# Four GNN layers on eight cores: high halves first, bias rows by DMA, layer norms on GpSimd, and another order of the queues

## The chip, the cores and the metric

One Trainium2 chip, all eight of its cores. Every core runs the same program on four of the 32 graphs; nothing passes between cores. A core has TensorE (PE in the profile, with its weight loads as PEld), VectorE (DVE), ScalarE (ACT), GpSimd (POOL) and SyncE (SP, which here only issues DMAs). The time of a run is the device time of the slowest core in microseconds. Three runs of the kernel before took 145.89, 145.23 and 158.65 us; their median is 145.89 us.

## The reference, cut to what matters

```
h = max(layernorm(x), 0);  x = x + L0(h, adj, W_qk, W_v)          # x, adj: 32 x 256 x 256
h = max(layernorm(x), 0);  x = x + L1(h, adj, adj, Wq, bq, ..., Wo, bo)   # 8 heads of 32
h = max(layernorm(x), 0);  x = x + L2(h, adj, W, b)
h = max(layernorm(x), 0);  x = x + L3(h, adj, Wv, bv, aw, ab, Wk, bk)

L0: q,k = split(h @ W_qk.T); v = h @ W_v.T
    w = softmax over nodes of rowsum((q @ k.T / 8) * adj);  out = w * v
L1: q,k,v = h @ W.T + b; attn = softmax(q @ k.T * scale * 2 adj); out = (attn @ v) @ Wo.T + bo
L2: (adj @ (h @ W + b)) / rowsum(adj)
L3: Xw = h @ Wv + bv; e = leaky_relu(sj + si + ab); T = adj*exp(e) / rowsum
    H = h@Wk[0] + (T h)@Wk[1] + (T T h)@Wk[2] + sum of bk;  out = relu(H)
layernorm(x) = (x - mean) / sqrt(var + 1e-5), along the last axis
```

All inputs are float32. There are sixteen layer norms per core: four layers times four graphs.

## The kernel before, in words

A graph's x is 256 x 256, held as two row blocks of 128 partitions (index `r`, NT = 2); the contracted dimension is two blocks of 128 (index `k`, KT = 2). A large product is computed in a split form: each operand is stored as a rounded high half (index 0, type float32r) and a low half (index 1, the rest), and the product is the sum of three passes (high, high), (high, low), (low, high), for each `k`: six matmuls per output block (`split_product`, L863). The high half is made by ScalarE (steps named `..._hi`), the low half by a subtraction on VectorE or GpSimd (`..._lo`). Operands with node rows on partitions are turned by TensorE transposes (`turn`, L857).

The work is a list of steps per graph: `stats`, `moments`, `rstd`, `norm`, `turn`, `xt_hi`, `xt_lo` for layers 0, 1 and 3 (layer 2 needs no transpose and has `norm2_hi`, `norm2_lo`), then products, then the residual add. Layer 1 has, for each of 8 heads, `scores`, `masked`, `neg`, `probs`, `probs_turn`, `turned`, then `context`, the scaling and `x2_mm`. The table `DUE` gives each step of each graph a due time, and every engine's queue is the list of its own steps in the order of these times (`steps_in_order`, L120); the times set nothing but this order. `FIRST_BANK` says which of the 8 PSUM banks a product uses; TensorE waits for the last reader of a bank before it claims it (`claim`, L844). `ON` says which engine does a step where several could: V, A or P for VectorE, ScalarE, GpSimd, one letter for each graph (or half or head). `FILL` and `WARM` are numbers of matmuls without use, ahead of the first data.

A layer norm: VectorE makes the statistics (`bn_stats`, L712), aggregates them (L717) and adds EPS to the variance with a tensor_scalar on 128 x 2 (L720). GpSimd raises it to -0.5 (`rstd`, L435, tensor_tensor with `pow`). The normalisation is two tensor_scalar of 128 x 256 with a mean and a rstd per partition (L724, subtract then multiply), all sixteen times on VectorE. GpSimd's other steps are `neg` (L417, the negated row maximum, which the exponentials of ScalarE wait for), `inv_wide` (L423), `c_hi` and `c_lo` (L427, L350), `adj_hi` and `adj_lo` (L454, L353), some weight splits (`split_lo`, L347), and some biases (`add_row`, L365) and products of layer 3 (L356, L359).

The bias rows of layers 1, 2 and 3 are wanted on all 128 partitions. ScalarE's queue loads b_o, b2 and the three rows of b_k to a few partitions; the step `rows_mm` (L896) spreads them by products with a column of ones: L902 for b_o, L904 for W_o times b_v in the same accumulation, L906 for b2, L907 for the sum of b_k. ScalarE copies the results out (`rows_sb`, L522).

## Time and profile before

| | us |
|---|---|
| median of three runs | 145.89 |
| the profiled execution, by its own time | 146.54 |
| span of its slowest core (core 2), first to last instruction | 144.7 |
| spans of the other seven cores | 141.8 to 143.1 |
| busy on core 2: PE / PEld | 133.4 / 120.5 |
| busy on core 2: DVE / ACT / POOL | 127.3 / 92.9 / 56.7 |
| chain that ended last: PE / DVE / DMA / issue | 62% / 19% / 6% / 6% |

Busy time is the union of an engine's instructions. Matmuls are pipelined and their ends are modelled, so how fast TensorE really goes is read from the starts of consecutive matmuls, not from its busy time. "Idle before" is the time in which the engine did nothing just ahead of a group, and the name behind it is what ended most of it. The chain is followed back from the last instruction, at each step to what released it. PEclk is the granted clock of TensorE as a share of full speed.

### The profile page before, as it was taken

The numbers are of one execution on the slowest core, as the hardware profiler recorded it, in microseconds if no ns is written. First come the engines' busy times: TensorE is split into PE (matmuls) and PEld (weight loads), VectorE is DVE, ScalarE is ACT, GpSimd is POOL, SyncE is SP. The second block draws the span as 40 slices with busy tenths as digits, with TensorE's granted clock in tenths as the row PEclk, the third lists the DMA queues.
The fourth block names the chain that finished last, engine by engine and source line by source line (L and its number), as shares of the span: only waits on it lengthen the run. The fifth ranks groups of instructions, "written<-read, shape, count | busy, mean of one in ns | idle before, by whom it ended". The sixth has DMA issues, their size and how long they took to land.

```text
span 144.7 us, 3615 instructions; the slowest of 8 cores (141.8 to 144.7 us)
## 1 busy us (share of the span) xinstructions
PE 133.4 (92%) x1224; PEld 120.5 (83%) x1224; DVE 127.3 (88%) x440; ACT 92.9 (64%) x259; POOL 56.7 (39%) x101
## 2 busy tenths in 40 slices
PE   5989699999999989999998899989999999999890
PEld 5979599978999977976865769966999999999780
DVE  2773999899999999989989999999999869999893
ACT  0362754644549999999999799974323966827030
POOL 2211415902410083537495689735403071440300
PEclk9999959999999999999999999999999999999999
DMA  4659980000000000000000000000000000002212
GB/s 137 168 162 317 284 271 11 0 0 0 5 2 0 5 2 0 5 2 0 5 2 0 7 0 0 5 0 0 5 0 0 0 7 0 0 0 77 72 52 93
DMA packets 6503, 6.13 MB, mean 42 GB/s; under 512 B 587, under 2 KB 6486, under 8 KB 6486
## 3 DMA queue, kind: packets, MB, share of 16 engines
q1 hardware_dynamic: 6320, 5.90, 13.0%
q8 instruction: 10, 0.16, 0.5%
q14 instruction: 7, 0.06, 0.1%
q10 hardware_dynamic: 166, 0.01, 0.1%
HBM read 4.86 MB, written 1.05 MB: 41 GB/s over the span
## 4 chain that ended last, share of the span: by engine, by line
PE 62%; DVE 19%; DMA 6%; issue 6%; SPq 2%; ACT 2%; POOL 0%; DVEq 0%
PE work L866 35%; PE work L860 10%; DMA x_even<-in_x 6%; PE work L971 5%; PE work L987 4%; DVE heads L788 3%; PE work L944 2%; DVE stats L712 2%; DVE spare L724 1%; PE work L881 1%; DVE spare L834 1%; DVE w_q L347 1%; DVE spare L627 1%; DVE x_even L839 1%; DVE rows L365 1%
## 5 line engine op out<-in xcount | busy, mean ns | idle before, releaser
L548 ACT ACTIVATE heads<-heads,s_neg 128x256 f32<-128x256 f32 x64 | 31.8, 503 | 0.0
L435 POOL TENSOR_TENSOR rstd<-var_eps,half 128x2 f32<-128x2 f32 x16 | 11.7, 731 | 33.2 <-DVE var_eps L720 32.8
L788 DVE CUSTOM_DVE_ANT_0 heads<-work,adj_n 128x256 f32<-128x256 f32 x64 | 23.1, 418 | 1.5 <-PE work L987 0.8
L866 PE MATMUL work<-w_h,xt_hl 128*128 128x256 f32 (+1 forms) x144 | 18.8, 284 | 0.0
L860 PE MATMUL work<-ident,heads 128*128 128x128 f32 x128 | 17.6, 277 | 0.3 <-DVE s_top L788 0.2
L866 PEld LDWEIGHTS work<-w_h,xt_hl 128*128 128x128 f32 x144 | 17.8, 189 | 0.0
L860 PEld LDWEIGHTS work<-ident,heads 128*128 128x128 f32 x128 | 13.9, 140 | 3.4 <-issue 1.8
L866 PE MATMUL work<-w_v,xt_hl 128*128 128x384 f32 (+1 forms) x96 | 16.0, 318 | 0.5 <-DVE w_v L693 0.5
L866 PEld LDWEIGHTS work<-w_v,xt_hl 128*128 128x128 f32 x96 | 14.5, 193 | 0.7 <-DVE w_v L693 0.7
L866 PE MATMUL work<-left_hl,right_hl 128*128 128x258 f32 (+1 forms) x96 | 12.7, 285 | 0.7 <-DVE right_hl L359 0.6
L417 POOL TENSOR_SCALAR s_neg<-s_top 128x2 f32<-128x2 f32 x32 | 7.3, 231 | 14.7 <-DVE s_top L788 14.6
L866 PEld LDWEIGHTS work<-left_hl,right_hl 128*128 128x128 f32 x96 | 11.8, 189 | 1.2 <-issue 1.1
L553 ACT ACTIVATE heads<-work 128x512 f32<-128x512 f32 x22 | 12.2, 594 | 0.4 <-PE work L860 0.3
L548 ACT ACTIVATION_READ_ACCUMULATOR heads<-heads,s_neg 128x1 f32 x64 | 12.4, 195 | 0.0
L724 DVE TENSOR_SCALAR spare<-x_odd,moments,rstd 128x256 f32<-128x256 f32 x24 | 10.2, 468 | 0.6 <-POOL rstd L435 0.6
L514 ACT ACTIVATE xt_hl<-work 128x512 fp32r<-128x512 f32 x12 | 7.2, 596 | 4.5 <-PE work L860 4.5
L971 PE MATMUL work<-right_hl,left_hl 32*128 32x256 f32 x192 | 7.9, 292 | 1.4 <-ACT heads L553 0.6
L712 DVE BATCH_NORM_STATS2 stats<-x_odd 128x6 f32<-128x256 f32 x24 | 9.0, 415 | 0.1
L971 PEld LDWEIGHTS work<-right_hl,left_hl 32*128 32x128 f32 x192 | 6.4, 183 | 3.2 <-issue 2.3
L987 PE MATMUL work<-heads,v_heads 128*32 128x256 f32 x128 | 8.6, 385 | 0.3 <-issue 0.3
L729 DVE SCALAR_TENSOR_TENSOR xt_hl<-work,xt_hl 128x512 fp32r<-128x512 f32 x12 | 8.2, 682 | 0.4 <-ACT xt_hl L514 0.4
L860 PE MATMUL work<-ident,spare 128*128 128x128 f32 x48 | 7.4, 278 | 0.2
(143 smaller groups left out, 303.3 us busy)
## 6 DMA issues: line engine op xcount, KB each, us to landing
x_even<-in_x SPq DMA_DIRECT2D x4, 256.0 KB, 5.2
adj_n<-in_adj SPq DMA_DIRECT2D x4, 256.0 KB, 7.9
out_x<-x_even SPq DMA_DIRECT2D x8, 128.0 KB, 1.9
heads<-in_L_gnn_Wk SPq DMA_DIRECT2D x3, 256.0 KB, 8.6
heads<-in_L_gnn_W_v SPq DMA_DIRECT2D x1, 256.0 KB, 5.4
heads<-in_L_gnn_Wq SPq DMA_DIRECT2D x1, 256.0 KB, 8.8
heads<-in_L_gnn_Wv SPq DMA_DIRECT2D x1, 256.0 KB, 7.7
heads<-in_L_gnn_Wo SPq DMA_DIRECT2D x1, 256.0 KB, 8.9
```

Source lines behind the costliest of these rows:

```text
L417: nc.gpsimd.tensor_scalar(s_neg[:, n], s_top[:, n], -1.0, None, ALU.mult).then_inc(s_neg_top, 1)
L435: nc.gpsimd.tensor_tensor(rstd[:, g, layer], var_eps[:, g, layer], half[:, :], ALU.pow).then_inc(s_rstd, 1)
L548: last = nc.scalar.activation(at, at, ACT.Exp, bias=s_neg[:, n, r:r + 1], accum_out=p_sum[:, n // HG, r, n % HG:n % HG + 1])
L553: nc.scalar.activation(heads[:, n % HEAD_RING], whole("probs_turn", n), ACT.Copy).then_inc(s_on[step, "A"], 1)
L712: last = nc.vector.bn_stats(stats[:, g, r], x_in(layer, g)[:, r])
L724: last = nc.vector.tensor_scalar(x_norm(g)[:, r, :], x_in(layer, g)[:, r, :], moments[:, g, layer, r, 0:1], rstd[:, g, layer, r:r + 1], AL ...
L729: nc.vector.scalar_tensor_tensor(out=flat(xt_hl[:, g, 1]), in0=whole(f"turn{layer}", g), scalar=0.0, in1=flat(xt_hl[:, g, 0]).bitcast(F32) ...
L788: last = nc.vector.tensor_tensor_reduce(heads[:, slot, r * N:(r + 1) * N], whole("scores", n)[:, r * N:(r + 1) * N], adj_n[:, g, r, :], SC ...
L860: last = nc.tensor.transpose(dst[:, k * 256 + r * P:k * 256 + (r + 1) * P], src(r, k), ident[:, :])
L866: last = nc.tensor.matmul(dst, lhs(p, k), rhs(q, k), start=n == 0, stop=n == len(passes) - 1)
L971: last = nc.tensor.matmul(whole(step, at)[:, r * N:(r + 1) * N], left_hl[rows_at, g, p, t, r * P:(r + 1) * P], right_hl[rows_at, g, q, t, ...
L987: last = nc.tensor.matmul(context_ps(n)[j * HD:(j + 1) * HD], v_heads[:, g, k, h * HD:(h + 1) * HD], heads[:, at % HEAD_RING, k * N:(k + 1 ...
```

## The change

It has six parts.

1. **Passes.** In `split_product` the passes that need only the high half of the operand made last come first, then a wait for the low half, then the rest. The product starts on the semaphore of the `_hi` step. Products that own two banks (`v0_mm`, `xw2_mm`, `y1_mm`) do the early passes of both row blocks before the wait. The number of matmuls is the same.
2. **Bias rows.** `rows_mm` becomes `bo_mm`, which holds L904's two products alone. b_o, b2 and the three rows of b_k come by five DMAs on SP's queue (`load_rows`, behind the last weight), each broadcast to 128 partitions. VectorE adds b_o to the product (`bo_sum`), GpSimd adds up the rows of b_k (`bk_sum`). The three small loads on ScalarE's queue and `rows_sb` go.
3. **Norms.** By `ON`, twelve of the sixteen normalisations are done by GpSimd (norm0 for graphs 0 and 3, norm1 for all, norm2 and norm3 for graphs 0 to 2), as (x + (-mean)) * rstd. GpSimd makes the negated mean first, a tensor_scalar on 128 x 2 behind `rstd`.
4. **Small forms.** The variance plus EPS is a tensor_reduce over a pair (variance, EPS); `w_prob` gets an accumulating output; `neg` on GpSimd has two operations, times -1 and times 1.
5. **Who does what.** Other letters in `ON`, shown below.
6. **Order.** New `DUE` and `FIRST_BANK` throughout; WARM 12 to 10, FILL 3 and 5 to 2 and 3. The two tables are left out below; the order of the steps that matter is told in the prediction.

```diff
-WARM = 12
+WARM = 10
...
 ON = {
-    "norm0": "VVVV", "adj_t": "AAAA", "split_lo": "-VPVVPPPP", "norm1": "VVVV", "x1_bias": "VPVV", "v1": "AAAV",
-    "turned": "AAAAVVVAAAVAAVAVVAVVAAAAAAVAAAAA", "adj_hi": "PPPP", "adj_lo": "PPPP", "inv_rows": "VAAAVVAA",
-    "c_hi": "PPPPPPPP", "c_lo": "PPPPPPPP", "x2_bias": "PPPV", "norm2": "VVVV", "norm3": "VVVV", "xw1": "AAAA",
-    "alpha": "VPPV", "alpha_lo": "PVVV", "xw0": "AAVA", "xw0_bias": "VPPV", "y1_lo": "VVVV",
+    "norm0": "PVVP", "adj_t": "AAAA", "split_lo": "-PVPPPVPV", "norm1": "PPPP", "x1_bias": "PPPP", "v1": "AAAA",
+    "adj_hi": "PPPP", "adj_lo": "PPPP", "turned": "AVVVAAAVVVAVVAAVVAVAAVAAVAAAVAAV", "inv_rows": "VAAVAAAA",
+    "c_hi": "PAPPPPAA", "c_lo": "PPPPPPVP", "x2_bias": "PPPP", "norm2": "PPPV", "norm3": "PPPV", "xw1": "VVVV",
+    "alpha": "PPPV", "alpha_lo": "PVPP", "xw0": "AVAA", "xw0_bias": "VVPV", "y1_lo": "PPVV",
 }
 FILL = {
-    ("turn0", 0): 3, ("turn0", 1): 5,
+    ("turn0", 0): 2, ("turn0", 1): 3,
 }
...
+                if step == "load_rows":
+                    sp.dma_start(bias_row(BO), b_o1.rearrange("(o n) -> o n", o=1).broadcast_to([P, D])).then_inc(s_bo_in, 16)
+                    sp.dma_start(bias_row(B2), b2.rearrange("(o n) -> o n", o=1).broadcast_to([P, D])).then_inc(s_b2_in, 16)
+                    sp.dma_start(bias_row(BK), b_k3[0:1].broadcast_to([P, D])).then_inc(s_bk_in, 16)
+                    for k in range(1, HOPS):
+                        sp.dma_start(bk_more[:, k - 1], b_k3[k:k + 1].broadcast_to([P, D])).then_inc(s_bk_in, 16)
...
+                if step == "bk_sum":
+                    pool.wait_ge(s_bk_in, 16 * HOPS)
+                    nc.gpsimd.tensor_tensor(bias_row(BK), bias_row(BK), bk_more[:, 0], ALU.add).then_inc(s_bk_pair, 1)
+                    pool.wait_ge(s_bk_pair, 1)
+                    nc.gpsimd.tensor_tensor(bias_row(BK), bias_row(BK), bk_more[:, 1], ALU.add).then_inc(s_bk_row, 1)
                 if step == "neg":
                     pool.wait_ge(s_masked, n + 1)
-                    nc.gpsimd.tensor_scalar(s_neg[:, n], s_top[:, n], -1.0, None, ALU.mult).then_inc(s_neg_top, 1)
+                    nc.gpsimd.tensor_scalar(s_neg[:, n], s_top[:, n], -1.0, 1.0, ALU.mult, ALU.mult).then_inc(s_neg_top, 1)
...
+                        if ON[f"norm{layer}"][g] == "P":
+                            nc.gpsimd.tensor_scalar(less_mean[:, g, layer], moments[:, g, layer, :, 0], -1.0, 1.0, ALU.mult, ALU.mult)\
+                                .then_inc(s_less_mean, 1)
+                    if step == f"norm{layer}":
+                        pool.wait_ge(s_rstd, nth_rstd[layer, g])
+                        pool.wait_ge(s_less_mean, nth_less_mean[layer, g])
+                        for r in range(NT):
+                            last = nc.gpsimd.tensor_scalar(x_norm(g)[:, r, :], x_in(layer, g)[:, r, :], less_mean[:, g, layer, r:r + 1],
+                                                           rstd[:, g, layer, r:r + 1], ALU.add, ALU.mult)
+                        last.then_inc(s_on[step, "P"], 1)
...
+                if step == "bo_sum":
+                    dve.wait_ge(s_bo_in, 16)
+                    dve.wait_ge(s_bo_ps, 1)
+                    nc.vector.tensor_tensor(bias_row(BO), whole("bo_mm", 0)[:, 0:D], bias_row(BO), ALU.add).then_inc(s_bo_row, 1)
...
-                        nc.vector.tensor_scalar(var_eps[:, g, layer], moments[:, g, layer, :, 1], EPS, None, ALU.add).then_inc(s_var, 1)
+                        nc.vector.tensor_reduce(var_eps[:, g, layer], moments[:, g, layer, :, 1:3], AX_X, ALU.add).then_inc(s_var, 1)
...
-                    nc.vector.tensor_scalar(w_prob[:, g], w_e[:, g], w_sum[:, g, 1:2], None, ALU.mult).then_inc(s_w_prob, 1)
+                    nc.vector.tensor_scalar(w_prob[:, g], w_e[:, g], w_sum[:, g, 1:2], None, ALU.mult, ALU.add, w_total[:, g:g + 1])\
+                        .then_inc(s_w_prob, 1)
...
+            def in_parts(late):
+
                 passes = [(k, p, q) for k in range(KT) for p, q in ((0, 0), (0, 1), (1, 0))]
+                return ([x for x in passes if not x[late]], [x for x in passes if x[late]])
...
+            def split_product(dst, lhs, rhs, late, low_half):
+
+                soon, later = in_parts(late)
+                multiply(dst, lhs, rhs, soon, True, False)
+                low_half()
+                return multiply(dst, lhs, rhs, later, False, True)
+
+            def by_rows(dst, xt, w, low_half):
+                for r in range(NT):
+                    last = split_product(dst[:, r], lambda p, k: xt[:, p, k, r * P:(r + 1) * P], lambda q, k: w[:, q, k, :],
+                                         LEFT, low_half if r == 0 else lambda: None)
                 return last
...
+            def by_rows_two_banks(dst, xt, w, low_half):
+
+                soon, later = in_parts(LEFT)
+                for passes in (soon, later):
+                    if passes is later:
+                        low_half()
+                    for r in range(NT):
+                        last = multiply(dst[:, r], lambda p, k: xt[:, p, k, r * P:(r + 1) * P], lambda q, k: w[:, q, k, :],
+                                        passes, passes is soon, passes is later)
                 return last
...
                 if step == "y1_mm":
                     pe.wait_ge(s_xw2, g + 1)
-                    hold(pe, "alpha_lo", g)
-                    by_rows(banks(step, g, D + 2), right_hl[:, g], left_hl[:, g]).then_inc(s_y2_ps, 1)
+                    pe.wait_ge(s_alpha_hi, g + 1)
+                    by_rows_two_banks(banks(step, g, D + 2), right_hl[:, g], left_hl[:, g], lambda: hold(pe, "alpha_lo", g)).then_inc(s_y2_ps, 1)
```

## Rows read from the trace of the kernel before

**Rows 1.** Cores: span, mean granted TensorE clock; one undisturbed and the slowest.

```profile
core 1: 142.9 us, clock 1.000
core 2: 144.7 us, clock 0.988
```

**Rows 2.** Stretches: length, busy (xcount) of each engine, PEclk, DMA share, GB/s.

```profile
18.35:50.00 31.65, 31.65 (x250) 29.83 (x250) 29.80 (x108) 19.77 (x57) 9.91 (x13) 0.95 0.10 32
50.00:70.00 20.00, 19.17 (x249) 15.92 (x247) 18.86 (x83) 18.96 (x64) 10.68 (x26) 1.00 0.01 2
70.00:98.00 28.00, 25.71 (x290) 20.53 (x292) 27.17 (x105) 25.91 (x87) 19.01 (x37) 1.00 0.01 2
98.00:122.00 24.00, 23.78 (x207) 22.86 (x200) 21.20 (x59) 11.76 (x24) 8.69 (x11) 1.00 0.01 2
```

**Rows 3.** Stretches of the load stage, columns as in group 2.

```profile
15.00:20.00 5.00, 3.57 (x24) 3.05 (x23) 4.93 (x18) 2.52 (x6) 1.99 (x2) 0.85 1.00 293
20.00:25.00 5.00, 5.00 (x31) 4.84 (x31) 4.71 (x15) 3.16 (x9) 1.48 (x2) 0.80 0.24 81
```

**Rows 4.** Waits of TensorE from 18.35 us on: total, times, longest.

```profile
PE work L881 <- DVE near_inv L738: 1.3, 1, 1.3
PE work L866 <- DVE right_hl L359: 0.6, 1, 0.6
```

**Rows 5.** Timeline of TensorE around the bias rows: start, us, group.

```profile
30.78 0.69 PE L902 MATMUL work<-spare,ones 1*128 1x256 f32 x2
31.40 1.13 PE L904 MATMUL work<-heads,cols 128*128 128x256 f32 x4
...
33.52 0.39 PE L866 MATMUL work<-xt_hl,w_q 128*128 128x256 f32 x1
```

**Rows 6.** Groups of VectorE: busy and mean ns of one, idle before.

```profile
L365 DVE TENSOR_TENSOR x_even<-x_odd,bias_rows 128x512 f32<-128x512 f32 x4 | 2.7, 678 | 0.0
L724 DVE TENSOR_SCALAR spare<-x_odd,moments,rstd 128x256 f32<-128x256 f32 x24 | 10.2, 468 | 0.6 <-POOL rstd L435 0.6
L720 DVE TENSOR_SCALAR var_eps<-moments 128x2 f32<-128x2 f32 x16 | 4.1, 256 | 0.5
L749 DVE TENSOR_SCALAR w_prob<-w_e,w_sum 128x2 f32<-128x2 f32 x4 | 2.3, 580 | 0.1
```

**Rows 7.** Timeline of the early stage: a normalisation, two weight splits, a small step.

```profile
14.77 0.73 DVE L724 TENSOR_SCALAR spare<-x_even,moments,rstd 128x256 f32<-128x256 f32 x2 [0.80 <-POOL rstd L435]
...
15.34 1.30 POOL L347 TENSOR_TENSOR w_k<-heads,w_k 128x512 fp32r<-128x512 f32 x1 [0.60 <-ACT w_k L497]
15.42 1.76 DVE L347 TENSOR_TENSOR w_q<-heads,w_q 128x512 fp32r<-128x512 f32 x1
...
26.29 0.95 DVE L720 TENSOR_SCALAR var_eps<-moments 128x2 f32<-128x2 f32 x1
```

**Rows 8.** Timeline in layer 2: a normalisation on VectorE and a bias on GpSimd.

```profile
92.24 1.69 DVE L724 TENSOR_SCALAR spare<-x_odd,moments,rstd 128x256 f32<-128x256 f32 x2
...
92.46 1.31 POOL L365 TENSOR_TENSOR x_even<-x_odd,bias_rows 128x512 f32<-128x512 f32 x1 [0.53 <-DVE x_odd L803]
```

**Rows 9.** Groups of GpSimd, columns as in group 6.

```profile
L435 POOL TENSOR_TENSOR rstd<-var_eps,half 128x2 f32<-128x2 f32 x16 | 11.7, 731 | 33.2 <-DVE var_eps L720 32.8
L417 POOL TENSOR_SCALAR s_neg<-s_top 128x2 f32<-128x2 f32 x32 | 7.3, 231 | 14.7 <-DVE s_top L788 14.6
L350 POOL TENSOR_TENSOR left_hl<-rows,left_hl 128x256 fp32r<-128x256 f32 x8 | 5.6, 705 | 0.3
L365 POOL TENSOR_TENSOR x_even<-x_odd,bias_rows 128x512 f32<-128x512 f32 x4 | 5.2, 1289 | 1.7 <-DVE x_odd L803 1.7
L427 POOL CAST left_hl<-rows 128x256 fp32r<-128x256 f32 x8 | 3.3, 412 | 2.1 <-DVE rows L798 1.9
```

**Rows 10.** Timeline, another graph: low half on VectorE, rstd on GpSimd.

```profile
111.23 0.68 DVE L761 SCALAR_TENSOR_TENSOR xt_hl<-spare,xt_hl 128x512 fp32r<-128x512 f32 x1
111.40 1.06 POOL L435 TENSOR_TENSOR rstd<-var_eps,half 128x2 f32<-128x2 f32 x1 [2.23 <-DVE var_eps L720]
```

More of the change, by code:

```diff
@@ L154, in on_scalar, with on_gpsimd @@
     return name[:-1] == "shift" and ON["norm" + name[-1]][g] == "A"
+def on_gpsimd(step):
+    _, name, g, _ = step
+    return name[:-1] == "rstd" and ON["norm" + name[-1]][g] == "P"
 def uses_before(plan):
@@ L183, in graph_layers_kernel @@
     nth_shift = nth([s for s in PLAN if on_scalar(s)], "shift")
+    nth_less_mean = nth([s for s in PLAN if on_gpsimd(s)], "rstd")
     BANK_BEFORE = uses_before(PLAN)
@@ L652, in _ @@
                 if step == "inv_rows":
+                    if g == 2:
+                        dve.wait_ge(s_bk_row, 1)
                     dve.wait_ge(s_inv_ps, n + 1)
@@ L869, in by_rows @@
-            def by_rows(dst, xt, w):
-                for r in range(NT):
-                    last = split_product(dst[:, r], lambda p, k: xt[:, p, k, r * P:(r + 1) * P], lambda q, k: w[:, q, k, :])
-                return last
-            def by_cols(dst, xt, w):
-                for f in range(KT):
-                    last = split_product(dst[:, f], lambda p, k: w[:, p, k, f * P:(f + 1) * P], lambda q, k: xt[:, q, k, :])
+                    op = nc.tensor.matmul(dst, lhs(p, k), rhs(q, k), start=first and n == 0, stop=last and n == len(passes) - 1)
@@ new lines, in by_cols @@
+            def by_cols(dst, xt, w, late, low_half):
+                for f in range(KT):
+                    last = split_product(dst[:, f], lambda p, k: w[:, p, k, f * P:(f + 1) * P], lambda q, k: xt[:, q, k, :],
+                                         late, low_half if f == 0 else lambda: None)
+                return last
+            def by_rows_two_banks(dst, xt, w, low_half):
[6 more added lines that the diff above has]
+                                        passes, passes is soon, passes is later)
```

212 lines of the change are left out of this document (114 added, 98 removed), and 51 rows, old and new, of tables (DUE, FIRST_BANK).

## The prediction

> **What bounds the kernel now.** I read the views from the whole to the part. The cores come first: core 1 took 142.9 us at full clock, core 2 took 144.7 us at a mean of 0.988 [rows 1]. A run is as long as its slowest core, so some 1.8 us of the profiled run belong to one core. The stretches say which engine has no time left. From 18.35 us to 50 TensorE is busy without a gap (31.65 of 31.65), from 98 to 122 in 23.78 of 24; between them it idles 0.83 us of 20 and 2.29 us of 28, 3.1 together [rows 2]. VectorE is nearly as full all the way (18.86 of 20, 27.17 of 28). ScalarE is full from 50 to 98 and has room after that. GpSimd has room except from 70 to 98, where it is busy 19.01 us of 28. So this is a TensorE kernel fed by a VectorE without slack: the time is what TensorE does, plus its idle time, plus a load stage and a tail. In the load stage core 2 had a second loss: granted clock 0.85 and 0.80 in 15 to 20 and 20 to 25 us [rows 3], a part of it at the lower level (1.2 GHz), worth 0.15 x 5 + 0.20 x 5 = 1.75 us. TensorE was busy 3.57 us of 5 as it fell. Its waits have few long entries: 1.3 us for the first graph's attention column, 0.6 us for a low half of layer 3 [rows 4].
>
> **The sum** is made against the profiled execution's own 146.54 us, of which the span is 144.7; 1.8 us lie around it. The median of the runs, 145.89, is 0.9956 of it.
>
> Bias rows. TensorE's full stretch holds 30.78 to 33.52 us for them, 2.74 us; L904 with its 1.13 us stays [rows 5]. Minus 1.6, on the path because TensorE has no gap there. The copies on ScalarE and its three small loads go as well, and free nothing that is waited for. Five broadcast loads stand on SP's queue behind the last weight and ahead of nothing but the stores, which come 100 us later; the DMA engines are at 0.24 in 20 to 25 us [rows 3]. They must land before `bo_sum`, about 26 us by its place behind the second graph's x1; I bound them between nothing and 1 us and take nothing, since the engines are free by then. If they were late, all of VectorE's queue behind `bo_sum` would stand.
>
> High halves first. No matmul goes. What goes is a wait for a low half: 0.6 us at the last graph's `y1_mm` [rows 4], now covered by its eight early matmuls. Minus 0.6. The others are covered already by other products in TensorE's queue, so I count them as nothing; with the cover gone each would cost up to a two-input pass of VectorE, 0.68 [rows 6].
>
> VectorE's load. Twelve pairs of norm at 0.73 [rows 7] go: 8.8. By `ON` four x-bias steps go, two `alpha_lo`, two `y1_lo`, one `alpha`, one `v1`, one half-size `inv_rows`: ten at 0.68 [rows 6] and one at 0.4, 7.2. What comes is five `turned`, four `xw1`, one `xw0_bias` at the same 0.68 and two half-size ones (`c_lo`, `bo_sum`): 7.6. Net 8.4 less. The small forms add to it: `w_prob` takes 0.580 and `var_eps` 0.256 on the mean for two elements [rows 6], one of these 0.95 [rows 7] just while GpSimd worked, so that the other fifteen average 0.21. If the new forms never wait for GpSimd, that is 16 x 0.05 + 4 x 0.37 = 2.3. VectorE loses some 10.7 us of 127. It is not on the path itself; it can give back TensorE's idle 3.1 us between 50 and 98, between nothing and all. ScalarE is as full there and loses only a few evacuations, so I take 60%: minus 1.9. What is late next is then ScalarE's exponentials.
>
> Here a page and a row differ. A normalisation pair, 512 elements in each partition, took 0.73 [rows 7], no less than a two-input addition of 512 with its 0.68 [rows 6]. By the Trainium skill (VectorE: DVE Perf Modes, "Mode 2×_2P"), a float32 tensor_scalar from SBUF to SBUF runs at two elements a cycle; with the skill's 58 + FD/Accel cycles (same page, section on the TRN2 errata) an estimate is 0.39 for a pair. By that only 4.7 of the 8.8 would go, the relief would be 7, and a smaller share of the idle time (I would say 1.4) would come back: 142.5 in place of 142.0. I go by the row.
>
> Early stage. The 1.3 us wait [rows 4] comes from a weight split on VectorE that took 1.76 where such a pass takes 0.68, with GpSimd on another split from 15.34 on [rows 7]. The change gives this split to GpSimd, and puts the next graph's statistics ahead of `w_own`. But GpSimd's split now comes up just as VectorE starts norm0 of graph 2 (14.77), and what that means is in [rows 8]: a norm pair took 1.69 beside a GpSimd bias that ended at the same time. So between nothing and minus 1.3; I take minus 0.4. The clock loss of 1.75 us [rows 3] may go with the wait, or stay, or come a second time, since there are fewer matmuls without use and norm0 of graph 0 ends later. Bounds minus 1.75 and plus 1.75, taken as nothing.
>
> GpSimd's norm. The trace has no GpSimd tensor_scalar of 128 x 256. The one-input cast of that size took 412 ns, the two-input subtraction 705 [rows 9]; two halves are 0.82 to 1.41. It has one tensor input, so I take it near the cast, 1.0. The negated mean is like `neg`, 0.23. Against VectorE's 0.73 each norm comes 0.5 us later. Twelve of them and the rest of `ON` (four x-biases, an `alpha`, two `alpha_lo`, two `y1_lo` and the two of `bk_sum`, less three `c_hi`, a `c_lo` and an `xw0_bias`) add 14.8 + 9.7 = 24.5 us to GpSimd's 56.7, which leaves it idle for over 40%. Behind each norm in its queue stand `neg` steps, for which ScalarE's exponentials wait, and the next graph's `rstd`. With four graphs in flight most of the 0.5 lies beside other work; cover fails at graph changes in layers 2 and 3. Between nothing and 12 x 0.9; taken as plus 0.6. The rest of the order I cost at nothing: it moves steps within queues, covered by TensorE's backlog.
>
> Sum: -1.6 - 0.6 - 1.9 - 0.4 + 0.6 = -3.9, so 142.6 in the profile's terms and, times 0.9956, **142.0 us**, 2.7% less.
>
> **Rivals.**
>
> *GpSimd becomes the bound in 70 to 98 us* (slower). It has 19.0 us of 28 there [rows 2]. By the new order five norms with their negated means come in, and three `c_hi` and one `c_lo` leave (1.9): at 1.25 a norm 23.3 us, at the two-input price 25.3. If GpSimd also waits for VectorE, as `rstd` did with 1.06 in place of 0.73 beside a two-input subtraction [rows 9, 10], 0.35 on each of ten halves makes 28.8: more than the stretch. Then norms of layers 2 and 3 reach TensorE 1.7 us late each (1.41 + 0.23 + 0.7 against 0.73, rounded up), four of the six uncovered: +6.8. With bias rows and low half still gained: 146.54 - 2.2 + 6.8 = 151.1, times 0.9956, 150.5. It decides from about 1.6 us for a norm pair, waits included. For it: GpSimd is fullest there, and [rows 8] shows one engine stopping the other. The Trainium skill says this twice (SBUF — State Buffer, "SBUF: two separate sides": the shared port pair is held for the whole instruction; GPSIMD Engine Reference, "Engine selection": elementwise work goes to VectorE, one-input work is roughly at line rate). The trace agrees on the stopping: 1.69 against 0.73. Against it: far fewer VectorE instructions of the kind that was stopped are left, eight norm halves for thirty-two. Chance 0.14.
>
> *The idle time forms anew.* Between 50 and 98 ScalarE is full as well (18.96 of 20, 25.91 of 28) [rows 2]; VectorE's relief then buys nothing, the early collision repeats, and +0.6 for GpSimd eats the low half. Only the bias rows stay: 146.54 - 1.6, times 0.9956, 144.3. Chance 0.22.
>
> *Everything comes.* All idle time between 50 and 98, the early wait and the clock loss go: 146.54 - 1.6 - 0.6 - 3.1 - 1.3 - 1.75 = 138.2, times 0.9956, 137.6. Against it: one undisturbed core is at 142.9, so it takes all eight without a loss. Chance 0.10.
>
> The forecast has 0.54, with a range of its own of 139.5 to 144.
>
> **The numbers.** A measurement of this kernel tells about 2% from no change: 143.0 and 148.8 are the marks. Below 143.0: 0.42 of the forecast's 0.54 and all of the third rival, 0.52. Between: 0.12, the second rival's 0.22, and a tail of the first, 0.02: 0.36. Above: 0.12. Range 138 to 147.5 leaves out half of the third rival and most of the first.
>
> **What would show it.** TensorE between turn1 of graph 0 and the first q or k product: only L904's four matmuls and the ones of `dots_mm`. VectorE's busy time near 116, GpSimd's near 81. GpSimd's norm half at 0.41 to 0.55; at 0.7 or more the first rival gains. `var_eps` and `w_prob` with no case over 0.3. No wait for an `alpha_lo`. TensorE's idle time between the first graph's scores and the last context under 2 us; if it is over 3 with ScalarE as releaser, the second rival holds; over 6 with GpSimd's norm as releaser in layers 2 and 3, the first. Wrong at the root I would be if TensorE's own work is longer in the new order, or if a bias load holds VectorE's queue.

## The result, and the profile after

Four runs of the changed kernel took 143.19, 140.14, 140.36 and 142.24 us, median **141.30 us**, beside 145.64 us for the kernel before on the same chip. By medians that is 4.3 us less. The ratio is 0.9644 with a 95% interval of 0.9604 to 0.9683: 3.6% less, 5.2 us. The forecast was 142.0 us in a range of 138 to 147.5. The same kernel in six later runs, on the chip of the last batch of experiments, gave 142.03 us beside 145.58, 3.6 us less by medians (ratio 0.964, 0.9551 to 0.973). Every kernel has some executions that are some per cent longer while some cores show a lower clock, so the ratios compare only the undisturbed (fast) runs, here two of the four and two of the six, and the medians all runs.

The profiled execution took 143.19 us. Its cores, by span and mean granted clock (all but cores 4 to 6):

```profile
core 0: 136.3 us, clock 1.000
core 1: 141.4 us, clock 0.975
core 2: 138.9 us, clock 0.993
core 3: 137.0 us, clock 0.988
...
core 7: 139.4 us, clock 0.988
```

Against [rows 1], the core at full clock went from 142.9 to 136.3 us, 6.6 less; but the slowest went only from 144.7 to 141.4. So two things have to be explained: why an undisturbed core is over 6 us shorter, and why so few cores are undisturbed. I use two numbers for them from here on. The first is the **full-clock span**: the median span of all cores, in all runs of a kernel, whose mean clock is at least 0.999. It is 142.0 to 142.3 us for the kernel before (in three batches) and 136.35 and 136.1 us for the changed one, 5.9 us less. For kernels with few such cores I add where a straight line through all cores' spans against their clocks stands at full clock. Spans of full-clock cores of one kernel scatter over 2 us or more, so a few tenths between two kernels say nothing. The second is the **mean clock** of all cores in all runs: 0.9916 to 0.9966 before, 0.9937 and 0.9924 after.

Busy time by engine on the profiled core (core 1), and the granted clock in 40 slices:

```profile
PE 129.5 (92%) x1208; PEld 119.7 (85%) x1208; DVE 117.2 (83%) x422; ACT 90.1 (64%) x253; POOL 81.5 (58%) x143
...
PEclk9996599999999999999999999999999999999999
```

DVE fell from 127.3 to 117.2 us and POOL rose from 56.7 to 81.5. On the full-clock cores (before core 1, after core 0) PE's busy time went from 132.3 to 127.8: 2.0 of that are the six bias products and 1.2 ten matmuls without use fewer at the start; the remaining 1.3 lies in no single group. The rest of the 6.6 is 2.1 less time without work for TensorE. It comes from 50 to 98 us. The stretches of core 0, columns as in [rows 2]:

```profile
18.35:50.00 31.65, 30.72 (x302) 28.60 (x301) 29.04 (x122) 23.50 (x73) 21.94 (x34) 1.00 0.19 33
50.00:70.00 20.00, 19.29 (x234) 16.24 (x233) 19.14 (x78) 19.09 (x68) 12.06 (x31) 1.00 0.01 2
70.00:98.00 28.00, 28.00 (x301) 24.79 (x300) 25.46 (x96) 22.09 (x69) 22.72 (x45) 1.00 0.01 2
98.00:122.00 24.00, 23.20 (x195) 22.82 (x195) 21.41 (x54) 12.74 (x24) 13.96 (x14) 1.00 0.04 12
```

TensorE idles 0.7 us in 50 to 98 where it idled 3.1, with not one gap from 70 to 98. Apart from 1.7 us at the start for the identity matrix that GpSimd makes, its waits on core 0 are all short, the long ones of [rows 4] are gone, and core 1 adds one of another kind. Total, times, longest, first three lines from core 0, the last from core 1:

```profile
PE work L1047 <- DVE s_top L826: 0.7, 1, 0.7
PE work L1020 <- ACT qk L551: 0.6, 1, 0.6
PE work L898 <- POOL spare L467: 0.4, 1, 0.4
...
PE work L898 <- DMA adj_n<-in_adj: 3.4, 1, 3.4
```

The groups of the new forms on core 0, columns as in [rows 6]:

```profile
L459 POOL TENSOR_TENSOR rstd<-var_eps,half 128x2 f32<-128x2 f32 x16 | 12.4, 777 | 14.3 <-DVE var_eps L757 14.2
L467 POOL TENSOR_SCALAR spare<-x_odd,less_mean,rstd 128x256 f32<-128x256 f32 x20 | 11.4, 581 | 0.9 <-POOL less_mean L461 0.9
L441 POOL TENSOR_SCALAR s_neg<-s_top 128x2 f32<-128x2 f32 x32 | 6.0, 192 | 11.6 <-DVE s_top L826 11.6
L461 POOL TENSOR_SCALAR less_mean<-moments 128x2 f32<-128x2 f32 x12 | 2.8, 232 | 0.0
L757 DVE TENSOR_REDUCE var_eps<-moments 128x2 f32<-128x4 f32 x16 | 2.5, 157 | 0.6
L786 DVE TENSOR_SCALAR_CACHE_REDUCE w_prob<-w_e,w_sum 128x2 f32<-128x2 f32 x4 | 0.9, 216 | 0.1
```

A norm pair costs GpSimd 2 x 0.581 = 1.16 us, near the 1.0 of the forecast (the four halves from `x_even` took 0.66 each). `var_eps` takes 157 ns in place of 256 and `w_prob` 216, with a read of its accumulator of 83, in place of 580 [rows 6]. Those two are of the slow core 2; core 1 before, at full clock, had 207 and 472.

### The profile page after: what moved, and what is told of

It is laid out like the page before. It is cut to its first block, busy times and chain, and to the rows that moved or that the text cites. A ratio compares the mean times of both kernels' runs of the same rounds, so it can differ in the third digit from the quotient of the medians.

```text
span 141.4 us, 3633 instructions; the slowest of 8 cores (136.3 to 141.4 us)
## 1 busy us (share of the span) xinstructions
PE 129.5 (92%) x1208; PEld 119.7 (85%) x1208; DVE 117.2 (83%) x422; ACT 90.1 (64%) x253; POOL 81.5 (58%) x143
## 4 chain that ended last, share of the span: by engine, by line
PE 77%; DVE 10%; DMA 7%; issue 2%; SPq 1%; DVEq 0%
PE work L908 44%; PE work L898 15%; DMA adj_n<-in_adj 7%; PE work L1063 6%; PE work L1047 5%; PE work L1020 2%; DVE x_even L877 1%; PE work L1070 1%; DVE spare L761 1%; PE work L943 1%; DVE spare L872 1%; DVE rows L377 1%; DVE xt_hl L766 1%; DVE spare L656 1%; DVE heads L826 1%
## 5 line engine op out<-in xcount | busy, mean ns | idle before, releaser
L826 DVE CUSTOM_DVE_ANT_0 heads<-work,adj_n 128x256 f32<-128x256 f32 x64 | 23.6, 418 | 1.2 <-PE work L1047 0.8
L459 POOL TENSOR_TENSOR rstd<-var_eps,half 128x2 f32<-128x2 f32 x16 | 12.9, 805 | 17.3 <-DVE var_eps L757 17.2
L908 PE MATMUL work<-w_v,xt_hl 128*128 128x384 f32 (+1 forms) x96 | 17.6, 338 | 0.0
L908 PEld LDWEIGHTS work<-w_v,xt_hl 128*128 128x128 f32 x96 | 16.2, 208 | 0.0
L441 POOL TENSOR_SCALAR s_neg<-s_top 128x2 f32<-128x2 f32 x32 | 5.9, 191 | 10.9 <-DVE s_top L826 10.8
L467 POOL TENSOR_SCALAR spare<-x_odd,less_mean,rstd 128x256 f32<-128x256 f32 x20 | 11.3, 576 | 0.9 <-POOL less_mean L461 0.9
L377 POOL TENSOR_TENSOR x_even<-x_odd,bias_rows 128x512 f32<-128x512 f32 x8 | 10.3, 1286 | 2.2 <-DVE x_odd L841 1.5
L579 ACT ACTIVATE heads<-work 128x512 f32<-128x512 f32 x17 | 9.4, 589 | 1.0 <-PE work L898 1.0
L681 DVE COPY heads<-work 128x512 f32<-128x512 f32 x15 | 9.9, 677 | 0.2
```

Of the source, the lines that this page charges most:

```text
L377: return e.tensor_tensor(dst, src, bias_row(n).unsqueeze(1).broadcast_to([P, NT, D]), ALU.add)
L459: nc.gpsimd.tensor_tensor(rstd[:, g, layer], var_eps[:, g, layer], half[:, :], ALU.pow).then_inc(s_rstd, 1)
L467: last = nc.gpsimd.tensor_scalar(x_norm(g)[:, r, :], x_in(layer, g)[:, r, :], less_mean[:, g, layer, r:r + 1], rstd[:, g, layer, r:r + 1], ...
L579: nc.scalar.activation(heads[:, n % HEAD_RING], whole("probs_turn", n), ACT.Copy).then_inc(s_on[step, "A"], 1)
L681: nc.vector.tensor_copy(heads[:, n % HEAD_RING], whole("probs_turn", n)).then_inc(s_on[step, "V"], 1)
L826: last = nc.vector.tensor_tensor_reduce(heads[:, slot, r * N:(r + 1) * N], whole("scores", n)[:, r * N:(r + 1) * N], adj_n[:, g, r, :], SC ...
```

## The experiments

Eleven kernels and the changed one once more ran, in three batches of four, each batch on one chip beside the kernel before. The first four and `b_norm` take the parts one by one into the kernel before, in its old order; the names with a_ start from the changed kernel.

**b_bias: the bias rows alone.** The kernel before with `bo_mm`, the broadcast loads, `bo_sum` and `bk_sum`; passes, forms, norms and order as before.

```diff
-    ... "rows_mm": (2701,), ... "rows_sb": (2946,), ...
+    ... "load_rows": (969,), "bo_mm": (2701,), ... "bo_sum": (2946,), "bk_sum": (3280,), ...
```

> The kernel before with the bias rows alone changed: five broadcast loads behind the last weight, the product of W_o and b_v, bo_sum and bk_sum; everything else, order included, as before. Theory of the sum (TensorE has no gap there): 1.6 us less than before, ratio 0.989. Rival (what goes only makes room for a wait, since VectorE is as full): ratio 0.997 to 1.0. Third possibility, the loads hold VectorE's queue at bo_sum: over 1.0.

Measured: 148.41 us, ratio 1.0155 (1.0074 to 1.0236): longer, and whether by 2% is open. The full-clock span is 141.7 us, only 0.5 below the kernel before (142.2 in this batch), and the mean clock fell from 0.9956 to 0.9906. The profile shows where: on seven of eight cores the granted clock halves between 25 and 31 us. Core 0, which stayed whole there, and core 3 (columns as in [rows 2]):

```profile
25.00:28.00 3.00, 3.00 (x22) 3.00 (x22) 2.46 (x12) 0.61 (x2) 1.94 (x2) 1.00 0.17 55
28.00:31.00 3.00, 2.27 (x16) 1.81 (x15) 2.90 (x13) 1.62 (x5) 0.00 (x0) 1.00 0.00 0
```

```profile
25.00:28.00 3.00, 3.00 (x21) 3.00 (x20) 1.64 (x9) 3.00 (x8) 3.00 (x4) 0.63 0.08 25
28.00:31.00 3.00, 3.00 (x15) 3.00 (x16) 0.80 (x8) 0.11 (x1) 1.60 (x2) 0.50 0.00 0
```

The spans were 142.0 us for core 0 and 147.5 for core 3. Core 0 also shows where the saved time went, at the place of the products removed (start, us):

```profile
28.64 1.04 PE L936 MATMUL work<-heads,cols 128*128 128x256 f32 x4
30.41 1.66 PE L902 MATMUL work<-xt_hl,w_q 128*128 128x256 f32 x12 [0.73 <-DVE xt_hl L765]
```

Four of the six removed products had stood between L904's four and the first q product [rows 5] and had covered VectorE's low half of layer 1; without them TensorE waits 0.73 us for it. That is half of the 1.5 us that are missing between the 2.0 of the products and the 0.5 of the span; the other half has no single wait. Taking 2 us of TensorE's work away shortened an undisturbed core by a third of what I had counted, and the clock fell more often. On five of the seven cores that lost it, TensorE had just waited 0.4 to 2.5 us for ScalarE, at 24 to 25.5 us, which no core of the kernel before does; the other two fell without such a wait. No core's VectorE waited for the loads at `bo_sum`, so it was not the third possibility that made the kernel longer.

**b_hi: the passes alone.** The kernel before with the new `split_product`, its callers and their waits.

```diff
+            def split_product(dst, lhs, rhs, late, low_half):
+                soon, later = in_parts(late)
+                multiply(dst, lhs, rhs, soon, True, False)
+                low_half()
+                return multiply(dst, lhs, rhs, later, False, True)
```

> The kernel before with the passes of high halves first alone; order, bias rows and norms as before. Theory of the sum: only the one wait of 0.6 us for the last alpha_lo goes, ratio 0.996. Rival (low halves set TensorE's pace in more places than the waits show, since the time of VectorE that they take is shifted): 1.5 to 2.5 us less, ratio 0.983 to 0.99.

Measured: 147.33 us (144.38 to 148.37), no usable ratio; full-clock span 141.6, 0.6 below before; mean clock 0.9909. Inconclusive in time. On the seven full-clock cores it is what the forecast's term said; the line through all cores stands at 141.0, 1.3 below the 142.25 of before. The wait for the last `alpha_lo` is gone, but TensorE's idle time in 50 to 98 us, where the forecast put nothing, is also smaller: 2.0 to 2.6 us by core, where the kernel before has 2.7 to 3.2.

**b_forms: the small forms alone.** The kernel before with the three other instructions.

```diff
-  nc.vector.tensor_scalar(var_eps[...], moments[:, g, layer, :, 1], EPS, None, ALU.add)
+  nc.vector.tensor_reduce(var_eps[...], moments[:, g, layer, :, 1:3], AX_X, ALU.add)
-  nc.vector.tensor_scalar(w_prob[:, g], w_e[:, g], w_sum[:, g, 1:2], None, ALU.mult)
+  nc.vector.tensor_scalar(w_prob[:, g], w_e[:, g], w_sum[:, g, 1:2], None, ALU.mult, ALU.add, w_total[:, g:g + 1])
-  nc.gpsimd.tensor_scalar(s_neg[:, n], s_top[:, n], -1.0, None, ALU.mult)
+  nc.gpsimd.tensor_scalar(s_neg[:, n], s_top[:, n], -1.0, 1.0, ALU.mult, ALU.mult)
```

> The kernel before with the small forms alone: variance plus EPS as a reduction, w_prob with an accumulating output, neg with two operations. Theory of the sum: VectorE is relieved of 2.3 us and gives back a part of TensorE's idle time, 0.4 us less, ratio 0.997. Rival (waits for GpSimd at these small steps set the early stage): 1.5 us less, ratio 0.99.

Measured: 144.34 us, ratio 0.9864 (0.9778 to 0.995). The full-clock span is 141.4, 0.8 less, and in this kernel the clock hardly ever falls (mean 0.9986): the profiled cores lay between 140.8 and 141.5 us, seven of them at 1.000. It is the only part that pays by itself: of the 2.0 us of the ratio 0.8 are on full-clock cores, the rest goes with a clock that stays up. TensorE's idle time in 50 to 98 us is 2.0 to 2.3 by core.

**b_three: these three together, old order.** The changed kernel's code with all tables of before (`DUE`, `FIRST_BANK`, `ON`, `FILL`, `WARM`, so that all norms are on VectorE) and the steps of the bias rows where b_bias has them.

```diff
-WARM = 10
+WARM = 12
...
-    ("turn0", 0): 2, ("turn0", 1): 3,
+    ("turn0", 0): 3, ("turn0", 1): 5,
```

> The kernel before with bias rows, passes and small forms together; norms on VectorE, its order and its engine letters as before. If the three add up by the sum: 2.6 us less, ratio 0.982, and the remaining 2.6 us of the whole change's 5.2 are its norms, letters and order. Rival (the order and the norms are what counts): ratio 0.99 or more. Rival the other way (they are all there is to it): ratio 0.965 to 0.97.

Measured over ten runs: 147.28 us, ratio 1.0057 (1.0007 to 1.0107). Full-clock span 141.4, 0.8 less (a line through all cores' spans against their clocks gives 140.7 at full clock, so 0.8 to 1.5), mean clock 0.9876. The single gains of 0.5, 0.6 and 0.8 do not quite add up, and the clock takes all of them back. As the first rival of the expectation had it, the rest of the 5.9 is in the norms and the order.

**b_norm: b_three plus twelve norms on GpSimd, old order.**

```diff
-    "norm0": "VVVV", ... "norm1": "VVVV", ... "norm2": "VVVV", "norm3": "VVVV",
+    "norm0": "PVVP", ... "norm1": "PPPP", ... "norm2": "PPPV", "norm3": "PPPV",
```

> The order and the other letters of the kernel before, with bias rows, passes and small forms of the change, and the twelve normalisations on GpSimd. Load theory: 2 us less than the same without them (140.7 to 141.4 us for a core at full clock), so cores at full clock near 139. Rival (the gain needs the order that was made for it: in the old one each norm comes late for TensorE): no gain, cores at full clock at 141 or above.

Measured over ten runs: 147.27 us, ratio 0.9962 (0.9892 to 1.0032); full-clock span 141.1, 0.3 less than b_three (by the line 141.0, 0.3 more: no difference that can be told); mean clock 0.9873. This is the run that tells most about VectorE's relief. Core 6 of both, first b_three, then b_norm:

```profile
50.00:70.00 20.00, 19.42 (x249) 16.36 (x242) 18.96 (x78) 18.91 (x68) 9.89 (x27) 1.00 0.01 2
70.00:98.00 28.00, 27.03 (x284) 21.45 (x283) 27.07 (x103) 23.86 (x78) 19.20 (x39) 1.00 0.01 2
```

```profile
50.00:70.00 20.00, 19.20 (x246) 16.31 (x250) 18.32 (x77) 19.02 (x67) 10.60 (x29) 1.00 0.01 2
70.00:98.00 28.00, 27.09 (x300) 21.80 (x294) 24.58 (x97) 24.60 (x81) 23.77 (x50) 1.00 0.01 2
```

VectorE's busy time in 50 to 98 us went from 46.03 to 42.90, and TensorE's idle time from 1.55 to 1.71 (over all cores 1.6 to 2.2 in b_three, 1.7 to 2.2 in b_norm). In the old order VectorE's relief buys nothing there; and about a third of the idle 3.1 of before had already gone in b_three, with every norm on VectorE.

**a_norm_v: the changed kernel with all norms on VectorE.** The reverse edit of b_norm's, in the new order.

```diff
-    "norm0": "PVVP", ... "norm1": "PPPP", ... "norm2": "PPPV", "norm3": "PPPV",
+    "norm0": "VVVV", ... "norm1": "VVVV", ... "norm2": "VVVV", "norm3": "VVVV",
```

> The changed kernel with all sixteen normalisations back on VectorE, at the same places of its order. Load theory (VectorE's relief is what gives TensorE its idle time back): VectorE has 8.8 us more, 1.9 us of TensorE's 3.1 us of idle time come back, 142.2 us where the changed kernel has 140.3, and the idle time between 50 and 95 us is seen again. Rival (the new order alone does it, VectorE's room is not needed): 140 to 140.7. Third (a norm on GpSimd costs more in latency than it relieves): under 140.

Measured: 148.81 us, ratio 1.0109 (0.997 to 1.0247), full-clock span 141.3, **5.0 more** than the changed kernel, where the load theory had 1.9; mean clock 0.9848. Core 5, at full clock:

```profile
18.35:50.00 31.65, 29.33 (x279) 27.60 (x278) 30.91 (x124) 21.80 (x65) 17.75 (x24) 1.00 0.26 39
50.00:70.00 20.00, 19.07 (x238) 15.08 (x236) 18.97 (x78) 18.63 (x65) 9.03 (x23) 1.00 0.01 2
70.00:98.00 28.00, 25.80 (x277) 22.04 (x275) 27.43 (x100) 22.36 (x74) 17.66 (x34) 1.00 0.01 2
```

and among its waits (total, times, longest):

```profile
PE work L898 <- DVE spare L761: 1.5, 4, 0.6
PE work L898 <- DVE xt_hl L766: 1.1, 2, 0.6
```

TensorE's idle time is back at 3.1 in 50 to 98 (0.93 + 2.20) and 1.4 larger in 18.35 to 50, with VectorE full (30.91 of 31.65) and named by the waits for a normalised x and a low half. So the same twelve norms are worth 0.3 at most in the one order and 5.0 in the other. The new order was made for norms on GpSimd; that its 141.3 is the best that norms on VectorE could give is not shown.

**a_low_first: the changed kernel with the old passes and waits.**

```diff
-                low_half()
-                return multiply(dst, lhs, rhs, later, False, True)
+            def split_product(dst, lhs, rhs):
...
-                    pe.wait_ge(s_xt_hi[1], g + 1)
+                    pe.wait_ge(s_xt[1], g + 1)
```

> The changed kernel with the passes and waits as before: every product waits for the low half first. In the old order the passes alone took some 0.6 to 1 us off a core at full clock. Theory: the new order counts on them in the same few places, 1.0 us more than the changed kernel. Rival (the new order puts products right behind the high halves everywhere, so that each of some thirty split products waits up to 0.68 us more): 3 us or more.

Measured: 146.70 us in five runs (143.0 to 147.55), no usable ratio; full-clock span 139.25, **2.9 more**; mean clock 0.9874. Up to the last context product core 1 of this kernel ran with core 0 of the changed one (92.4 us and 92.2), and its last matmul began at 135.1 us and 132.2: all 2.9 lie in layers 2 and 3, where product waits for product. TensorE's waits there, from 92.4 us on:

```profile
PE work L904 <- DVE xt_hl L766: 0.9, 2, 0.6
PE work L904 <- POOL right_hl L371: 0.6, 1, 0.6
PE work L904 <- DVE left_hl L374: 0.5, 1, 0.5
PE work L904 <- DVE xt_hl L799: 0.3, 1, 0.3
```

All five are for low halves, of x, `alpha` and `y1`, 2.3 us together; core 0 of the changed kernel has none of them and 0.8 us of other waits in that stretch. So some 1.5 of the 2.9 is seen in waits, and the rest has no single one.

**a_old_forms: the changed kernel with the three old small forms.** The diff is b_forms' read backwards.

> The changed kernel with the old small forms (tensor_scalar for the variance and w_prob, neg with one operation). GpSimd is now busy 81 us instead of 57, so that a small step of VectorE meets it more often: by the port theory the old var_eps waits on the mean up to 0.3 us, each wait standing in the chain of a norm, and the kernel takes 1 to 2 us more. Rival (VectorE has room now, small waits are covered): at most 0.3 us more.

Measured: 143.59 us, ratio 0.97 (0.9565 to 0.9836); full-clock span 137.8, **1.4 more**; mean clock 0.9871. The groups of the profiled core go back up, though not all the way to [rows 6]:

```profile
L757 DVE TENSOR_SCALAR var_eps<-moments 128x2 f32<-128x2 f32 x16 | 3.7, 228 | 0.6
L786 DVE TENSOR_SCALAR w_prob<-w_e,w_sum 128x2 f32<-128x2 f32 x4 | 1.2, 304 | 0.1
```

On core 5, at full clock, the two groups are at 306 and 431 ns. There the loss lies ahead of the first scores, which begin at 35.9 us instead of 34.8, and which wait 0.7 us for a low half of VectorE. I read it as small steps that are late and hold the chain to that low half; the trace shows the wait, not the chain. Core 5 also waits 1.6 us for GpSimd's first norm at 7 us, but that is not the forms': cores of the changed kernel wait up to 1.2 us there and two of a_both, with the new forms, 1.5 and 1.6.

**a_subtract: GpSimd's norm in VectorE's form.** The changed kernel without the negated mean: GpSimd subtracts the mean and multiplies.

```diff
-   nc.gpsimd.tensor_scalar(less_mean[...], moments[...], -1.0, 1.0, ALU.mult, ALU.mult)
-   ... x_in(layer, g)[:, r, :], less_mean[:, g, layer, r:r + 1], rstd[...], ALU.add, ALU.mult)
+   ... x_in(layer, g)[:, r, :], moments[:, g, layer, r, 0:1], rstd[...], ALU.subtract, ALU.mult)
```

> The changed kernel with GpSimd's norm in the form that VectorE uses (subtract the mean, then multiply), without the negated mean. If the form is as fast (0.55 us a half): 0.2 us less in each norm's chain and in GpSimd's queue, time equal or 0.3 us less. Rival (GpSimd subtracts slowly, which is why it has another form): halves of 0.8 us or more, and since the new order counts on these norms, 2 us or more longer.

Measured: 147.91 us, ratio 1.0156 (1.0103 to 1.0209), longer than before and 5.9 us longer than the changed kernel beside it. No core ran at full clock (mean 0.9789). The groups of the profiled core:

```profile
L463 POOL TENSOR_SCALAR spare<-x_odd,moments,rstd 128x256 f32<-128x256 f32 x20 | 24.8, 1245 | 0.5
L894 PE MATMUL work<-ident,spare 128*128 128x128 f32 x48 | 7.8, 285 | 5.8 <-POOL spare L463 4.3 <-ACT heads L575 0.8 <-issue 0.5
```

One operation other, on the same operands' sizes, and the half takes 1245 ns where the form with an addition took 581. A pair is 2.5 us, past the 1.6 from which my first rival decides, and TensorE waits 4.3 us for it. But the four waits are at 8, 21, 30 and 59 us, in layers 0 and 1; from 70 us on, where the rival put them, there is none, and GpSimd is busy 23.4 of 28 us from 70 to 98. So a slow norm costs much of what the rival feared, but in another place, and not because GpSimd is full.

**a_dots: the narrow products moved.** In the changed kernel the clock falls at 28 to 31 us on cores 3, 4, 6 and 7. Core 3 and core 0 there (start, us):

```profile
26.78 0.95 PE L974 MATMUL work<-cols,spare 128*128 128x2 f32 x8
27.59 1.22 PE L978 MATMUL work<-cols 128*128 128x1 f32 x8
28.67 2.91 PE L908 MATMUL work<-xt_hl,w_k 128*128 128x256 f32 x12
```

```profile
27.60 0.95 PE L974 MATMUL work<-cols,spare 128*128 128x2 f32 x8
28.41 1.03 PE L978 MATMUL work<-cols 128*128 128x1 f32 x8
29.31 1.67 PE L908 MATMUL work<-xt_hl,w_k 128*128 128x256 f32 x12
```

Twelve products take 2.91 us on core 3 and 1.67 on core 0, right behind `dots_mm`, whose matmuls have two columns and one. a_dots puts `dots_mm` and `edge_weights` behind `k1_mm` of graph 2, some 15 us later.

```diff
-    ... "dots_mm": (2652,), ... "edge_weights": (3167,), ...
+    ... "dots_mm": (4100,), ... "edge_weights": (4140,), ...
```

> The changed kernel with the sixteen matmuls of one and two columns (dots_mm) moved from 27 us, where they stand behind sixteen of 65 columns and a transpose, to behind k1_mm of graph 2 in layer 1, and edge_weights with them. Clock theory (TensorE's granted clock falls where narrow products follow one another): the falls at 25 to 35 us become rare, the mean granted clock goes from 0.99 to 0.997 or more, and the slowest core comes to 138 to 139.5 us of span, 1.5 us or more under the changed kernel; cores at full clock stay at 136.4. Rival (the falls come from the sum of the chip's load, not from this place): as many falls as before, no gain.

Measured over twelve runs: 144.48 us, ratio 0.9867 (0.9816 to 0.9917), 2.4 more than the changed kernel beside it; full-clock span 138.3; mean clock 0.9830. The forecast that full-clock cores stay at 136.4 missed by 1.9: core 2, at full clock, has among others two waits of TensorE that core 0 of the changed kernel has not, 0.8 us for a high half where the products had stood and 0.7 for the edge weights. So the edit costs time by itself, and the 2.4 are not the clock's alone. Most falls moved with the products: six cores of the profiled run lose clock between 44 and 53 us, and five of these not near 28. Core 0:

```profile
42.68 0.95 PE L974 MATMUL work<-cols,spare 128*128 128x2 f32 x8
43.49 1.03 PE L978 MATMUL work<-cols 128*128 128x1 f32 x8
45.23 1.11 PE L898 MATMUL work<-ident,heads 128*128 128x128 f32 x4 [0.71 <-DVE w_h L644]
46.00 2.66 PE L908 MATMUL work<-xt_hl,w_q 128*128 128x256 f32 x12
```

The sixth, core 7, lost clock in both places. At the first one no narrow products stand any more; TensorE had just waited 1.4 and 0.8 us for VectorE:

```profile
27.00:32.00 5.00, 3.69 (x19) 3.43 (x20) 4.71 (x25) 1.24 (x4) 4.24 (x8) 0.62 0.18 58
```

So the place of most falls follows the narrow products (and here the 0.71 us wait for the edge weights behind them), and they are not needed for one. That they alone can cause it is not shown, since the wait came with them. I had expected the falls to become rarer; they became more frequent.

**a_both: a_dots, and `v0_mm` ahead of the adjacency's transposes.** Aimed at the other place, the wait for the first adjacency load.

```diff
-    ... "adj_turn": (910, 1168, 1575, 1820), ...
+    ... "adj_turn": (1168, 1420, 1575, 1820), ...
```

> As the one before, and the first product v0_mm ahead of the first adjacency transpose, the second ahead of the second. In the changed kernel TensorE waited up to 3.6 us for the first adjacency load on three of eight cores. Theory: those waits go, another 0.5 to 1 us off the slowest core. Rival (later steps of layer 0 wait for the adjacency instead, and the wait only moves): no difference to the one before.

Measured: 143.53 us, ratio 0.9824 (0.977 to 0.9877), full-clock span 138.3, mean clock 0.9868: the intervals of a_both and a_dots overlap, and both kernels take longer than the changed one. No core of the profiled run waits for an adjacency load any more, so the waits went as intended, and the time did not come back with them.

**a_again: the changed kernel once more**, beside a_subtract, a_dots and a_both.

> The changed kernel once more, beside the three that follow. Cores at full clock at 136.4 us, as before; the time of the slowest core 140 to 143 us, by how many cores lose clock between 25 and 35 us.

Measured over six runs: 142.03 us, ratio 0.964 (0.9551 to 0.973); full-clock span 136.1, mean clock 0.9924, all as expected. No kernel of this study beat it.

## Why the prediction held, and where its steps did not

The total was right: 142.0 against 141.3. Several of its steps were not, and the total stood because their errors had opposite signs: the bias rows were counted too high and the clock's loss at nothing, the norms in their order too low. That these nearly cancelled was luck.

| step | forecast | in the old order | in the new order |
|---|---|---|---|
| bias rows | -1.6 | -0.5 (b_bias) | not measured apart |
| passes | -0.6 | -0.6, by the line -1.3 (b_hi) | -2.9 (a_low_first) |
| small forms | within the relief | -0.8 (b_forms) | -1.4 (a_old_forms) |
| norms to GpSimd | relief -1.9, price +0.6 | -0.3, by the line +0.3 (b_norm to b_three) | -5.0 (a_norm_v) |
| all, full-clock span | -3.9 | -1.2 (b_norm) | -5.9 |

(All in us of the full-clock span. The last column's numbers may not be added: each says what is lost if one part is taken out of the whole.)

**Bias rows: mis-sized.** The matmuls went as predicted, but the full-clock span fell by 0.5, not 1.6. "On the path because TensorE has no gap there" was the step that failed: a busy engine in a stretch does not say that the work behind it is ready. The bias products were themselves the cover of a low half, and 0.73 us came back as a wait in b_bias. With the high halves first that wait should have cover again, so that the two parts belong together, which no run shows apart; in b_three the line through all cores allows up to 1.5 us for the three. The load of `b_o` was bounded by 0 and 1 and taken as nothing; on core 0 VectorE waited 0.8 us for it, with no wait of TensorE behind it.

**Passes: the one wait right, the rest not nothing.** I took one wait's 0.6 from [rows 4] and gave the rest nothing because other products cover it. In the old order that wait went, and with it some 0.7 us of the idle time between 50 and 98 us (b_hi, mean of the cores 2.35 where before has 3.02). In the new one the queue behind the last context is tighter, and five uncovered low halves and their consequences are 2.9.

**VectorE's relief: the load right, its worth not.** Busy time fell by 10.1 us on the profiled core (8.5 between full-clock cores), forecast 10.7; TensorE's idle time in 50 to 98 fell by 2.4 (3.1 to 0.7), forecast 1.9. But b_norm shows that the relief alone moves none of it, and a_norm_v that without it the new order has all of it again. Four kernels say it at once: with the norms on VectorE the full-clock span is 141.4 us in the old order and 141.3 in the new one; with twelve on GpSimd it is 141.1 and 136.35. Neither alone gives more than 0.3 us, both together 5. It is a product of relief and order, and "the rest of the order I cost at nothing" was the step that failed hardest. "Order" here is `DUE` and `FIRST_BANK` with the other letters of `ON`, `WARM` and `FILL`; which of them the relief needs is open. The relief by the small forms was read from core 2 and is smaller elsewhere: b_forms at full clock has VectorE busy 124.0 us, before 125.3, 1.3 less where the sum had 2.3.

**The price of a norm pair on VectorE: the row held.** Twelve norms moved between b_three and b_norm changed VectorE's busy time on core 6 by 7.6 us (123.7 to 116.1), 0.63 each; between a_norm_v and the changed kernel by 10.6 (127.4 to 116.8), 0.88 each. The row had said 0.73. An estimate by the Trainium skill (VectorE: DVE Perf Modes, "Mode 2×_2P") makes it 0.39, 4.7 us for twelve; the trace does not agree.

**GpSimd's norm: the price was right.** The pair took 1.16 us where the forecast had 1.0, the negated mean 0.23 as forecast; POOL came to 81.5 us for the 81.2 forecast. TensorE waits 0.4 us for it on core 0 and 1.1 on core 1, of the order of the +0.6 but not where I had put it: both waits are for the first norm, at 7 us, and at the graph changes of layers 2 and 3 there is none. Its rival did not happen, and a_subtract shows that a fast norm was a matter of one operation: at 2.5 us a pair the kernel is at 147.9. The Trainium skill advises against it (GPSIMD Engine Reference, "Engine selection": elementwise work goes to VectorE); here twelve of sixteen on GpSimd are 5.0 us of full-clock span better than none, and in the wrong form they are worse.

**Early stage.** Scores begin 1.6 to 2.4 us earlier (34.8 against 36.4 and 37.2 on two full-clock cores of before). The 1.3 us wait, of which I had counted 0.4, is gone, but only cores 2 and 6 of before had had it (1.3 and 0.8), and no core at full clock, so it is no part of the 5.9. Against that core 1 waits 3.4 us for the first adjacency load, which I did not foresee: the kernel now reaches the transposes of graph 0 early enough to stand before the load on some cores (the first adjacency product starts at 9.3 to 12.6 us by core; five cores wait 0.3 to 3.6 us, where before four waited 0.9 to 1.3).

**Clock: taken as nothing, and it was a loss.** In the one profiled run before, one core was at 0.988; in the one after, five were there or lower. That run is the worst of the four: in the two shortest two cores each were. A single fall shows as some 3.4 us at 0.5, the lower level of 1.2 GHz, and a line through all cores of the changed kernel gives 1.5 us of span for each 0.01 of mean clock. A fall costs a core some 1.5 to 2 us, and since the run is as long as its slowest core, one fall anywhere sets it. Core 1 was down for twice that, right behind its wait for the adjacency:

```profile
8.00:12.00 4.00, 0.98 (x7) 0.56 (x6) 2.36 (x6) 2.02 (x4) 0.00 (x0) 0.92 0.88 260
12.00:18.00 6.00, 5.50 (x21) 5.40 (x21) 3.31 (x13) 0.98 (x2) 0.69 (x1) 0.50 1.06 309
```

TensorE had been busy 0.98 us of 4 before it. But core 2 had waited 3.6 us for the same load, was busy as little, and kept its clock:

```profile
8.00:12.00 4.00, 0.98 (x8) 0.67 (x7) 2.37 (x5) 1.31 (x3) 0.00 (x0) 1.00 0.94 217
12.00:18.00 6.00, 5.43 (x35) 5.40 (x36) 3.08 (x13) 2.68 (x6) 1.67 (x2) 1.00 1.00 282
```

So a wait comes before many falls and does not decide one. That 5.9 us on undisturbed cores are 5.2 by the ratios, and only 4.3 and 3.6 by the medians of all runs, I put down to the falls, which is argued and not shown; in the second comparison the mean clock was 0.9924 beside 0.9966 before. The kernel before had 0.9956, 0.9916 and 0.9966 in the three batches, and the 0.9916 is due to one run of 157.57 us, without which it is 0.9957. Ten of the eleven other kernels lie between 0.979 and 0.991, and b_forms at 0.9986, so the falls do go with the kernel; by what is open.

The marks set ahead: no wait for an `alpha_lo` (right), `var_eps` and `w_prob` under 0.3 (right), TensorE's idle time in the middle under 2 us (0.7), GpSimd's norm half at 0.41 to 0.55 (0.58, just outside). Between turn1 of graph 0 and the first k product stand only the sixteen of `dots_mm`; the product of W_o and b_v had moved ahead, to 17.7 us.

## What to carry to other kernels

An instruction stream that is full is not yet a path: taking work off a busy engine pays only if the next work is ready, so a part's worth is to be measured inside the order that will run it; passes, forms and norms were worth 0.3 to 0.8 us each by full-clock cores in the old order and 1.4 to 5.0 in the one made for them. On many cores, look at the granted clock of each core and count falls, since the slowest core decides. Before moving elementwise work to GpSimd, time the exact form there: add-then-multiply and subtract-then-multiply differ by a factor of two.

## What was not expected of the hardware

- GpSimd's tensor_scalar of 128 x 256 with two per-partition operands took 581 ns as (add, multiply) and 1245 ns as (subtract, multiply).
- GpSimd's small negation with two operations (times -1, times 1) took 192 ns in the changed kernel and 206 to 210 in b_forms; with one it took 231 in the kernel before [rows 9] and 216 in a_old_forms.
- On VectorE 128 x 2 elements took 157 ns as a tensor_reduce, in all sixteen cases between 156 and 160, and as a tensor_scalar 256 ns on the mean on core 2 of before, with cases up to 0.95 us [rows 6, 7], 207 on core 1 and 306 on core 5 of a_old_forms.
- A kernel with less TensorE work can have the lower granted clock: b_bias ran six matmuls fewer (and moved loads and copies) and had a mean clock of 0.9906 against 0.9956, and b_forms, with no matmul changed, had 0.9986. What decides it was not settled. Many falls lie behind stretches in which TensorE waited or ran narrow products, and most of those in a_dots moved with these; but core 2 of the changed kernel kept its clock behind a wait of 3.6 us, and core 7 of a_dots lost it where no narrow products stood.
